# Swapping the queues of two first loads, and moving one zero product on TensorE, in a fused attention and expert layer

### Which function is being tuned?

```python
def proj(x, W):
    y = jnp.einsum('bsh,oh->bso', x, W)
    return y.reshape(B, S, N_HEADS, HEAD_DIM).transpose(0, 2, 1, 3)
q = proj(hidden_states, Wq)
k = proj(hidden_states, Wk)
v = proj(hidden_states, Wv)
...
q = q * cos + rotate_half(q) * sin
k = k * cos + rotate_half(k) * sin
scale = HEAD_DIM ** (-0.5)
attn = jnp.einsum('bhsd,bhtd->bhst', q, k) / scale
attn = jax.nn.softmax(attn, axis=-1)
out = jnp.einsum('bhst,bhtd->bhsd', attn, v)
```

### What does the change do?

The first half of `xt` is issued first in ScalarE's queue, and `wk_sb` takes its place, second in the sync queue. Every load keeps its size and semaphore. One product of zeros with 512 columns is added between the angles and the projections, and the one ahead of the third parts is dropped.

```diff
-WARM, WAITING, PLACING = 5, 0, (3, 2, 2, 1)
+WARM, WAITING, PLACING = 5, 1, (3, 2, 2, 0)
...
             sp.dma_start(tab_sb[0:TAB_PAD, :], tab.bitcast(BF16)).then_inc(tab_loaded, 16)
-            sp.dma_start(xt[:, COLS[0]], x_t[:, COLS[0]]).then_inc(xt_loaded, 16)
+            sp.dma_start(wk_sb[:, :, :], w_k.rearrange("j d o -> d j o")).then_inc(wk_loaded, 16)
             sp.dma_start(xt[:, 2 * P:], x_t[:, 2 * P:]).then_inc(xt_rest_loaded, 16)
             sp.dma_start(wq_sb[:, :, :], w_q.rearrange("j d o -> d j o")).then_inc(wq_loaded, 16)
...
-            act.dma_start(wk_sb[:, :, :], w_k.rearrange("j d o -> d j o")).then_inc(wk_loaded, 16)
+            act.dma_start(xt[:, COLS[0]], x_t[:, COLS[0]]).then_inc(xt_loaded, 16)
             act.wait_ge(warm_set, 1)
```

### What did one profiled run look like?

One profiled execution on the slowest core, in us unless ns is written; L12 is line 12 of the kernel. 1 busy time (PEld: TensorE's weight loads), 2 busy tenths in 40 slices (PEclk: granted clock), 3 DMA queues, 4 the chain that ended last, 5 costly groups with the idle time before them and its releaser, 6 DMA issues.

```text
span 92.6 us, 2924 instructions; the slowest of 8 cores (90.3 to 92.6 us)
## 1 busy us (share of the span) xinstructions
PE 79.4 (86%) x1153; PEld 52.1 (56%) x1153; DVE 66.7 (72%) x130; ACT 60.3 (65%) x126; POOL 42.9 (46%) x110
## 2 busy tenths in 40 slices
PE   5769999899898898789999999997999969988500
PEld 2058533434474566546777677665787747976300
DVE  4205865999899879088999999739641778797661
ACT  4501237454499677976897798697989948795400
POOL 7402780071860100120274446426248627999980
PEclk9999999999999999999999999999999999999965
DMA  1797399300000445100000000000000000000001
GB/s 27 135 228 239 48 149 123 40 7 0 2 0 2 65 71 82 28 5 0 0 9 0 11 2 0 7 2 1 7 1 7 2 27 0 0 7 0 0 28 57
DMA packets 4100, 3.28 MB, mean 35 GB/s; under 512 B 968, under 2 KB 3560, under 8 KB 4088
## 3 DMA queue, kind: packets, MB, share of 16 engines
q1 hardware_dynamic: 2936, 2.16, 11.1%
q0 software_dynamic: 880, 0.82, 7.5%
q10 hardware_dynamic: 272, 0.13, 0.5%
HBM read 3.04 MB, written 0.26 MB: 36 GB/s over the span
## 4 chain that ended last, share of the span: by engine, by line
PE 57%; DVE 14%; ACT 12%; issue 5%; POOL 5%; DMA 4%; POOLq 1%; SPq 0%; ACTq 0%
PE aux_ps L578 14%; DVE negmax L869 10%; PE exp_ps L560 9%; PE max_ps L533 6%; DMA xt<-in_x_t 4%; PE max_ps L388 4%; ACT probs L752 4%; ACT probs L799 4%; PE aux_ps L403 3%; PE max_ps L560 2%; ACT kq_op L696 2%; DVE scaled L965 1%; POOL rstd L1133 1%; PE aux_ps L501 1%; PE max_ps L427 1%
## 5 line engine op out<-in xcount | busy, mean ns | idle before, releaser
L869 DVE TENSOR_REDUCE negmax<-max_ps 128x2 f32<-128x1024 f32 x32 | 37.7, 1214 | 4.5 <-PE max_ps L533 4.5
L752 ACT ACTIVATE probs<-exp_ps 128x512 f32<-128x512 f32 x40 | 22.2, 594 | 5.0 <-PE exp_ps L560 4.6
L578 PE MATMUL aux_ps<-probs,v_op 128*32 128x128 f32 x512 | 17.3, 276 | 0.2 <-ACT probs L799 0.2
L560 PE MATMUL exp_ps<-kq_op 64*128 64x128 bf16 x208 | 14.9, 218 | 1.7 <-ACT probs L752 1.3
L578 PEld LDWEIGHTS aux_ps<-probs,v_op 128*32 128x32 f32 x512 | 13.0, 109 | 2.4 <-issue 0.4
L533 PE MATMUL max_ps<-kq_op 64*128 64x512 bf16 x64 | 13.7, 381 | 0.7 <-DVE negmax L869 0.2
L560 PEld LDWEIGHTS exp_ps<-kq_op 64*128 64x128 bf16 x208 | 9.5, 94 | 7.3 <-issue 3.3
L1062 POOL CAST negpart<-negmax 128x8 bf16<-128x8 f32 (+1 forms) x8 | 1.5, 189 | 12.7 <-DVE negmax L869 12.7
L799 ACT ACTIVATE probs<-exp_ps 128x1024 f32<-128x1024 f32 x6 | 6.1, 1022 | 0.9 <-issue 0.8
L533 PEld LDWEIGHTS max_ps<-kq_op 64*128 64x128 bf16 x64 | 4.1, 93 | 4.7 <-ACT kq_op L696 1.1
L799 ACT ACTIVATE probs<-max_ps 128x1024 f32<-128x1024 f32 x6 | 6.1, 1024 | 0.4 <-PE max_ps L560 0.4
(11 more groups left out here) (211 smaller groups left out, 170.1 us busy)
## 6 DMA issues: line engine op xcount, KB each, us to landing
kq_op<-parts_q SPq DMA_DIRECT2D x8, 64.0 KB, 2.5
post_sb<-in_post SPq DMA_DIRECT2D x1, 460.0 KB, 6.6
spread_sb<-in_spread SPq DMA_DIRECT2D x1, 320.0 KB, 5.7
xt<-in_x_t SPq DMA_DIRECT2D x2, 128.0 KB, 4.1
upm<-in_up_main POOLq DMA_DIRECT2D x1, 256.0 KB, 3.9
dnm<-in_down_main POOLq DMA_DIRECT2D x1, 256.0 KB, 5.6
out_y<-y_out SPq DMA_DIRECT2D x4, 64.0 KB, 1.6
wk_sb<-in_w_k ACTq DMA_DIRECT2D x1, 128.0 KB, 2.8
```

The lines of the kernel that those rows point to most:

```text
L560: m = mm(BANK[exp_bank(e)][:, P * t:P * (t + 1)], kq_op[rows, j, P * t:P * (t + 1)], kq_op[rows, j, SEQ + P * c:SEQ + P * (c + 1)], start= ...
L578: m = mm(pv_ps[rows:rows + VCOLS, P * a:P * (a + 1)], v_op[:, t, 2 * pair_of(a, i) + w, :], probs[:, q % RING, j, P * t:P * (t + 1)], star ...
L752: nc.scalar.activation(probs[:, q % RING, e % 4, :], BANK[exp_bank(e)], ACT.Exp, scale=SCALE)\
L869: nc.vector.tensor_reduce(negmax[:, n, :], max_ps[:, 2 * (n % 2):2 * (n % 2) + 2, :], AX.X, ALU.max, negate=True).then_inc(max_taken, 1)
```

### How fast was the old version?

| | |
|---|---|
| time, median of 3 runs | 93.68 us (93.61 to 93.83) |
| the profiled execution's own time | 94.45 us |
| span of its slowest core (core 5) | 92.6 us |
| spans of cores 0 to 7 | 92.4, 90.3, 91.0, 91.1, 90.4, 92.6, 91.0, 90.7 us |
| mean granted TensorE clock of cores 0 to 7 | 0.992, 0.994, 0.987, 0.983, 0.995, 0.978, 0.987, 0.995 |
| TensorE busy with products, core 5 | 79.4 us (86%) |
| DVE, ScalarE, GpSimd busy, core 5 | 66.7, 60.3, 42.9 us |
| issue to landing, core 5: `wk_sb` (ScalarE's queue) | 2.8 us |
| issue to landing, core 5: the halves of `xt` (sync queue), median of two | 4.1 us |
| issue to landing, core 5: `wq_sb`, the larger part of `spread_sb` (sync queue) | 4.3, 5.7 us |

### Faster or slower?

The edit saved 0.89% of the run time.

| | before | after |
|---|---|---|
| median of 4 executions | 93.75 us (93.61 to 93.83) | 92.90 us (92.76 to 93.04) |
| ratio after / before | | 0.9911, 95% interval 0.9891 to 0.9931 |
| profiled execution, its own time | 94.45 us | 92.90 us |
| span of its slowest core | 92.6 us (core 5) | 91.1 us (core 5) |
| spans of all cores | 90.3 to 92.6 us | 90.0 to 91.1 us |

The kernel became 0.9% faster, by 0.85 us. In the profile the slowest core gained 1.5 us; the fastest cores gained almost nothing (90.3 to 90.0). What went is the distance of two cores from the rest. The profiled execution before took 94.45 us and is not one of the four timed ones (93.61 to 93.83), so the profile shows more of the effect than the medians do.

What follows compares the result with a forecast made beforehand. The prediction took the slowest core's starting chain, up to the first product of the scores at 15.07 us, to set the end. Dropped product 0.2 us plus 0.1 us for the rest: 93.68 - 0.3 = 93.4 us, range 92.4 to 94.1.

Steps and rivals of the forecast that it cites:

- The swap brings little: First loads, sync queue: whichever load stands second likely lands near 5.2 us again, so the swap by itself should bring little.
- The zero product ahead of the projections fills an idle gap and costs nothing: Slow core, between angles ending at 4.15 us and projections starting at 5.35: the added product costs nothing there.
- one chance in five that it keeps the pace: Eight projection products on core 5: shorter gap keeps the quick pace, gaining up to 1.7 us; chance one in five.
- The dropped product brings 0.2 us: Placing of the third parts on TensorE: could start near 13.6 us instead of 13.81, about 0.2 us off the chain.
- the sum: Whole kernel: 0.2 us from the dropped product plus 0.1 us as mean of the rest, 93.68 - 0.3 = 93.4 us.
- The idea that the end moves with the first product of the scores: Slowest core: the 77.5 us after the scores start at 15.07 are untouched, so moving that start moves the end.
- The warning that the keys' weights could land 0.6 us later: Sync queue: weights land some 0.6 us later than the input's half did, delaying later loads too; 94.1 us.

### Why was the prediction right in direction and wrong in its reason?

The cause of the outcome is the swap of the two loads. With the swap alone, the kernel took 93.08 us in the median beside 94.16 for the kernel before on the same chip; with both zero products changed and the loads left alone it took 94.33, and with only the added zero product 93.89. Before, the first half of the input, second in the sync queue, sometimes lands 4.0 to 4.2 us after its issue; the projections then start after 5.3 us, and in all three such records they ran at the slow pace, 3.75 us for eight products. One such core sets the time of the whole chip. In the profiled executions this goes together without exception. With a half that landed after 5 us somewhere the kernels took 94.43 to 94.52 us (3 executions), with none 92.78 to 93.07 (5 executions). One step from there to the measured 0.85 us is not shown: the four timed executions of the kernel before took 93.61 to 93.83 us, between these two groups, and their cores are not on record. Taking off the 1.85 us between the time and the longest span of the profiled execution (94.45 and 92.6), their slowest cores were near 91.9 us, an estimate; that they too had a late half is likely but not seen.

Point by point:

- *The swap brings little, since whichever load stands second in the sync queue lands near 5.2 us again.* This is the step that failed. It put the swap's worth near nothing; on the slowest core the projections, which wait for the two swapped loads, ended 1.53 us earlier, and that is all but about 0.2 of the 1.75 us by which the scores start earlier. The keys' weights in that place took 2.5 to 3.6 us from issue to landing in all 32 core records of the four profiled kernels that have the swap, and the input's half, first in ScalarE's queue, took 2.5 to 3.4. Neither landed after 4.8 us. In the 24 core records with the old loads, the half took 2.3 to 3.3 us in 21 and 4.0 to 4.2 in three. The prediction took the 4.03 us of one core for a property of the place; it was something that happens to that load in that place on some cores and in some executions: on two cores of the profiled execution, and on none in another kernel with the loads as before.
- *The zero product ahead of the projections fills an idle gap and costs nothing; one chance in five that it keeps the pace.* In the one late core that had it (loads as before) 0.98 us stayed idle and the pace was still 3.75 us for eight products. There was no quick pace to keep: a product of 128x512 bf16 took 0.63 us before the wait (the angles at 3.52 us, core 5 before, and the added product itself at 3.94) and 0.39 only later (at 13.49). What the prediction took for a pace lost in the gap is the slow pace of the start, which on some cores ends before or within the projections and on the three late ones with the loads as before only behind them. After the swap there is no gap to fill. The operands are there at 4.5 us on the slowest core, and the projections start at 4.86, behind the zero product, so that it costs up to 0.4 us at that point. In the time that is not visible: 93.06 us with it, 93.27 without it, on different chips.
- *The dropped product brings 0.2 us.* The mechanism is right, the size is right only for the slowest core. From the start of DVE's step that makes the third parts to TensorE's placing of them, the traces have 0.68 to 0.69 us without the product. With it they have 0.92 on the slowest core before, but 0.72 on the other late core, and 0.71 to 0.80 on the cores with the swap alone. There the gain is 0.02 to 0.12 us, and no median shows it.
- *The time: 93.4 us, 92.4 to 94.1.* Measured 92.90, a gain of 0.85 us where about 0.3 was forecast. That it lies inside the range is in part luck: the sum gave everything but the dropped product 0.1 us, and room for more was in the range only through the one chance in five that the added product would keep a quick pace. The quicker pace did come and gave 1.04 us on the slowest core, but it went with the earlier loads, as the added product did not bring it to a late core. The idea that the end moves with the first product of the scores held: from there to the end of the span it is 77.5 us on the slowest core before and 77.8 after. The warning that the keys' weights could land 0.6 us later than the half had came out the other way, by 0.7 us on core 5 (4.5 us against 5.22).

The gain is not a constant. The kernel before had 19 of 25 executions above 93.9 us on the chip where the swap alone was timed. On another chip it was below 93.3 us in 5 of 7 executions and took 92.90 us in the median, against 93.06 with the whole change. Among executions in which no core stands apart the change brought nothing there (ratio 1.0018, 0.9983 to 1.0053), nor did the swap alone on the chip with the 19 of 25 (1.0017, 0.9957 to 1.0077). The whole change itself was not timed there. What the change does is to make the executions above 93.9 us rare, not to make the others better. The kernel before had 19 of them in 25 and 2 in 7. The kernels with the swap, alone, with the dropped product or whole, had 3 in 28: one with cores 0 to 3 at a granted clock near 0.82, and two with a single core at 93.4 or 94.4 us, of which no trace was kept. So the swap does not rule out a core that stands apart.

Left open: why the input's half was late in the second place of the sync queue and the weights never were. Both are 128 KB; the half goes in 128 pieces of 1 KB, the weights in 256 of 512 bytes. The size of the pieces alone is unlikely to be the reason: the second half of the input has the same pieces, and where it stood second in the sync queue it landed after 2.7 to 3.6 us on all eight cores. With the half behind the weights in ScalarE's queue it was late on seven of eight cores, which speaks for the place in line or the moment of issue and against the sync queue itself. No run separated those two. Open too is what makes the slow pace last on a late core.

### What carries over to other kernels?

When one profiled execution shows a load landing a microsecond late on some of the cores, read that load on every core and in several executions before taking its latency for a constant: the kernel's time is that of the unluckiest core. A load that is late behind another one is worth a try as the first in a queue: the input's half was late on 3 of 24 cores behind the table, on 7 of 8 behind the keys' weights, and on none of 32 as the first. That is no rule for every load, as the keys' weights behind the table were never late. A filler ahead of a wait is only free as long as the wait is there; when the loads come earlier, it is itself on the chain.

### What did the runs show of the hardware that was not expected?

- The length of a wait does not by itself decide the pace of the products behind it. With both operands in ScalarE's queue the eight projection products took 3.75 us after 0.45, 0.97, 1.35 and 1.46 us of idle time on four cores, 1.97 us after 1.50 and 1.72 on two others, and 3.37 after 1.59 on one more. The granted clock is shown as 1.00, the upper of its two levels (2.4 GHz), in the stretch of the slow products (5.35 to 9.10 us, core 5 before) just as in that of the quick ones (3.94 to 6.00 us, core 4 before).
- The Trainium skill, "TensorE: Matmul & The Clock Gate", section "Seeing it yourself", warns that the trace's clock events have been observed to be unreliable. The rows here agree: eight products of one shape take 3.75 us or 1.97 at the same granted clock, so at the start of a kernel the durations say more than the clock row.
- The second half of the input, third in the sync queue, is late at times even with the swap: 4.7 us from issue in one core of the kernel with the swap and the dropped product. That core's span was 90.8 us, below the slowest at 91.1. What counts is which load is late, not that one is.
